# Attention and gated FFN on one core: VectorE takes the rests of q ahead of the next batch's normalising

**Profile.** How to read it: one execution, slowest core, us unless ns; L and a number is a source line. 1 busy time by engine, 2 the same in 40 slices (tenths; PEclk the granted TensorE clock), 3 DMA queues, 4 the chain that set the end, 5 groups by cost and what they waited for, 6 DMA issues and landing times. The chain is left out here.

```text
span 6182.7 us, 105638 instructions
## 1 busy us (share of the span) xinstructions
PE 5425.4 (88%) x24252; PEld 2301.0 (37%) x24652; DVE 5257.8 (85%) x8691; ACT 4840.9 (78%) x8370; POOL 3589.5 (58%) x7156
## 2 busy tenths in 40 slices
PE   7786688999998998989999999899998998968887
PEld 4443233333333333333333333333333333325665
DVE  6665889999998999999999999999999999946665
ACT  3343888999997998989999999899998998943333
POOL 2222666667775676766667776666676676632221
PEclk9888899999999999999999999999999999988998
DMA  4433111111111111111111111111111111113332
GB/s 141 159 137 127 51 44 44 53 52 54 50 52 47 49 52 46 50 48 49 53 51 54 52 50 54 45 53 51 54 52 49 48 50 49 44 51 114 113 112 75
DMA packets 397969, 398.56 MB, mean 64 GB/s; under 512 B 206320, under 2 KB 273904, under 8 KB 397296
## 3 DMA queue, kind: packets, MB, share of 16 engines
q1 hardware_dynamic: 397296, 391.50, 20.3%
HBM read 288.36 MB, written 102.24 MB: 63 GB/s over the span
## 5 line engine op out<-in xcount | busy, mean ns | idle before, releaser
L956 ACT ACTIVATE sign_out<-Z,tneg 128x1024 bf16<-128x1024 f32 x2816 | 3209.9, 1141 | 187.8 <-DVE Z L1104 159.0
L1254 PE MATMUL ps_m<-PR,v_in 128*64 128x512 f32 x4096 | 2115.1, 613 | 0.0
L811 POOL TENSOR_SCALAR Y<-Z,y_scale,y_bias 128x1024 f32<-128x1024 f32 x1024 | 1363.1, 1339 | 201.4 <-issue 182.4
L1104 DVE TENSOR_SCALAR_CACHE_REDUCE Z<-ps_s,shift_in 128x1024 f32<-128x1024 f32 x1024 | 1276.4, 1280 | 195.0 <-PE ps_s L1221 126.9
L979 ACT ACTIVATE PR<-ps_d 128x512 f32<-128x512 f32 x2048 | 1216.6, 594 | 250.1 <-PE ps_d L1243 208.0
L1115 DVE MAX8 cand<-Y 128x8 f32<-128x1024 f32 x1024 | 1232.5, 1213 | 0.0
L1219 PE MATMUL ps_s<-ka,qa 128*128 128x512 bf16 x1921 | 748.4, 390 | 421.6 <-DVE Z L1104 380.5
L1110 DVE TENSOR_SCALAR Y<-Y 128x1024 int32<-128x1024 int32 x1024 | 843.6, 824 | 17.1 <-POOL Y L811 17.1
L1240 PE MATMUL ps_d<-qb,kb 128*128 128x512 bf16 x2048 | 777.7, 380 | 40.7 <-issue 40.6
L1243 PEld LDWEIGHTS ps_d<-identb,M 128*128 128x128 bf16 x8192 | 630.6, 98 | 486.4 <-issue 3.5
L1221 PE MATMUL ps_s<-kb,qb 128*128 128x512 bf16 x2048 | 792.5, 387 | 8.0 <-issue 1.7
(11 more groups left out here) (193 smaller groups left out, 5756.4 us busy)
## 6 DMA issues: line engine op xcount, KB each, us to landing
qa<-q_parts SPq DMA_DIRECT2D x512, 128.0 KB
ka<-k_parts SPq DMA_DIRECT2D x256, 128.0 KB
ka<-k_parts SPq DMA_DIRECT2D x512, 64.0 KB
qb<-q_parts SPq DMA_DIRECT2D x256, 128.0 KB
kb<-k_parts SPq DMA_DIRECT2D x512, 64.0 KB
q_parts<-p_qp SPq DMA_DIRECT2D x16, 1536.0 KB, 5.2
k_parts<-p_kp SPq DMA_DIRECT2D x16, 1536.0 KB, 5.2
att<-oT SPq DMA_DIRECT2D x256, 66.0 KB
```

What stands on the lines that cost most here:

```text
L811: nc.gpsimd.tensor_scalar(Y[t % YRING][:, :], zo[:, t, :], y_scale[:, t:t + 1], y_bias[:, t:t + 1], ALU.mult, ALU.add).then_inc(y_ready, 1)
L956: nc.scalar.activation(sign_out[t % 2][:, :], source[:, t, :], ACT.Sign, bias=at[:, t:t + 1], scale=BELOW, accum_out=acc[r][:, t:t + 1]).t ...
L1104: nc.vector.tensor_scalar(zn[:, t, :], ps_s[t % 2][:, :], shift_in[old][:, t:t + 1], None, ALU.add, ALU.max, accum_out=top[:, t:t + 1]).th ...
L1254: nc.tensor.matmul(ps_m[nh * COLS:(nh + 1) * COLS, :], v_in[par][:, t, :], PR[j % PRING][:, :], start=(t == 0), stop=(t == T - 1)).then_in ...
```

**Starting point.**

| what | before |
|---|---|
| median of three runs (lowest, highest) | 6183.07 us (6176.97, 6184.27) |
| the profiled execution: its time, its span | 6184.49 us, 6182.7 us |
| granted PE clock, mean of the span | 0.956 |
| busy: PE, DVE, ACT, POOL | 5425.4, 5257.8, 4840.9, 3589.5 us |
| last DVE instruction of the first stage | at 572.68 us |
| one round of the first stage, from PE's first q product (326.84 us) to the next (362.88 us) | 36.04 us |

**Task.**

```python
n = layernorm(x)
q, k, v = n @ Wq + bq, n @ Wk + bk, n @ Wv + bv      # 8 heads of 32
s = q @ k.T / sqrt(32)                               # per batch and head
s = where(s < 512th largest of its row, -1e9, s)
x = x + (softmax(s) @ v) @ Wo + bo
h = layernorm(x)                                     # then a gated FFN
xr, xk = mixes of h with the row before it (mu_r, mu_k)
out = x + sigmoid(xr @ W_r.T) * (square(relu(xk @ W_k.T)) @ W_v.T)
```

**Patch.** In DVE's round the calls of `q_left` for the four banks now come ahead of `normalise`; before they came behind it. No instruction is added, taken away or altered, and no wait.

```diff
                     last.then_inc(v_taken, 1)
 
-                if do_x:
-                    normalise(b + 1, old)
                 if do_p:
                     for u in range(U):
                         q_left(u)
+                if do_x:
+                    normalise(b + 1, old)
                 if do_t:
                     dve.wait_ge(s_done, b - 1)
```

**Effect.** Faster: a run takes 1.3% less time than it did.

The changed kernel takes 6097.26 us (median of four runs, 6092.58 to 6101.62), the kernel before beside it 6182.09 us. The ratio is 0.9865, with a 95% interval of 0.9853 to 0.9877: about 85 us less. Predicted were 6083 us, 100 us less than the 6183.07 us from which the prediction started.

The account below looks back on a forecast made before the run. TensorE sets the first stage's round, almost always multiplying or held up by other engines. 14 rounds x 7.2 us = 101 us off the kernel before (6183.07 us) gave 6083 us, range 6066 to 6108.

Parts of the forecast that it names:

- The main cause: First stage: TensorE stands 5.8 us before the k product, then runs 6.7 us at clock 0.53; rests first leave about 1 us.
- The delay of the normalising: DVE's normalising begins inside GpSimd's subtraction, waits for 337.7 and ends near 340.0 as before: 2 us of delay absorbed.
- the two exclude each other: DVE's normalising and GpSimd's subtraction seem to exclude each other: one of eight instructions takes 4041 ns, the middle one 404.
- the case that GpSimd's subtraction holds up q's rests too: DVE's rests of q also wait for GpSimd's subtraction: a round still gains 5.5 us, kernel 6106 us; no separate chance given.
- The rival view of the gain: Follow-up rival: gain is VectorE's own round, which lost 1.85 us to inverse roots, some 3.6 to GpSimd; no chance given.
- The size of the sum: First stage: 14 rounds x 7.2 us = 101 us, with nothing later in the program changed.
- The saving of a round: First stage: TensorE starts turning normalised rows at about 340.2 in place of 347.8, so a round loses about 7.2 us.
- Round 1: First stage: not set apart in the prediction; the 7.2 us saving was said to hold in 14 rounds.
- the case that the normalising pays its 4 us anew: DVE's normalising again pays its 4 us: a round still gains 5.5 us, kernel 6106 us; no separate chance given.
- its strongest way to a slower kernel: Normalising ends at 342 or later, TensorE's clock drops: 14 rounds gain 5, lose 15 us or so, about 6320; slower 0.02.
- the first round has no such hold: First round of the first stage: no hold before the k product, so it is left out of the 14 rounds that gain.

**Why the prediction was right, and where its sizes were off.**

**The main cause held.** The kernel became faster because TensorE no longer stands in front of its k product while VectorE normalises, and no longer makes the products behind that standing at a low clock. The prediction said so: TensorE, which sets the round, stood ahead of its k product for rests of q that VectorE took only behind its normalising, and then ran slowly; with the rests first it would make both first k products at once and stand about 1 us for the normalised rows. The change took the 5.8 us of standing down to 1.15 us and brought the granted clock of rounds 2 to 14 from 0.89 to 1.00. These rounds fell from 35.18 to 28.40 us on average, 13 x 6.78 = 88.1 us, and that is where the gain lies. With the old order of VectorE, and 92 products that nobody reads to keep TensorE busy through its hold, the clock stayed at 1.00 and a round took 33.03 us: 2.15 us of the 6.78 are the clock's and 4.63 us the standing's.

**The delay of the normalising was free in rounds 2 to 14, as predicted.** The normalising was said to begin 2 us later and to end at the same distance behind GpSimd's subtraction, as a wait inside it absorbs the delay. Counted from its round's first q product, it begins at 8.46 us in place of 6.64 us and ends at 12.96 us in place of 12.94 us. In one round of the changed kernel it begins at 293.59 us, inside GpSimd's subtraction (291.61 to 295.68 us), and ends at 298.09 us; one of its instructions takes 2243 ns in place of 4041 ns, and the other seven about 400 ns. With GpSimd's subtraction moved ahead of its inverse roots, none of 128 such instructions took over 416 ns, so the long one comes from the meeting with GpSimd: the two exclude each other. The Trainium skill, page "SBUF — State Buffer", section "Who interferes with whom", states this: a VectorE instruction in a mode that uses two ports, such as a tensor_scalar may be in, and a GpSimd instruction want the same port pair, and whichever starts second is blocked until the other ends. The trace agrees on the blocking, with 4041 and 2243 ns against 402 ns; in which mode the instruction ran, no run shows. The same section states that a VectorE instruction with at most one SBUF input outside those modes isn't blocked; here the trace agrees as well, as a rest of q that ran within GpSimd's subtraction took 0.75 us, like any other (the 64 rests of the changed kernel took 741 to 752 ns). So the case that GpSimd's subtraction holds up q's rests too, which the prediction had allowed for, did not come.

**The rival view of the gain fell.** It might have come from VectorE's shorter round. With two rests ahead of the normalising and two behind it, VectorE ran the full length of GpSimd's subtraction again (one instruction of 4052 ns) and was busy 23.8 us a round, as before the change, but the round stayed at 28.6 us, and the kernel took 6091.09 us. What counts is that the rests that the first two k products need come first. With the other two behind the normalising, rounds 0 and 1 took 24.25 and 28.58 us, each later round to the fourteenth 0.23 us more than with all four ahead, and the first stage ended 8.2 us earlier: the full swap costs something in the first rounds that it need not cost.

**The size of the sum failed in three terms.** The prediction was 14 rounds of 7.2 us, 101 us, and nothing elsewhere; the profiled executions show 82.8 us.

- *The saving of a round.* It was read from a single round of 36.04 us. That was among the longest: before the change the rounds took about 36.0, 35.1 and 34.6 us by turns, since the clock came back sooner or later behind the hold (0.86 in the longest, 0.90 in the others), and their mean was 35.18 us. The saving was 6.78 us a round and not 7.2, which makes 5.5 us over 13 rounds. The sum doesn't follow from the prediction's own times either: turning at 340.2 in place of 347.8 us is 7.6 us, which is what that one round lost (36.04 to 28.40 us). With 7.6 us the sum would have been 106 us and the miss larger, so that the smaller figure came nearer by luck.
- *Round 1.* It was counted as one of the 14 and saved 0.85 us, 6.4 us less than assumed. The normalising took 8.25 us there: its last instruction met GpSimd's next subtraction, that for q, and was held up a second time. TensorE stood 5.38 us and the clock fell. The prediction had the case that the normalising pays its 4 us anew, but gave it a gain of 5.5 us a round; the fall of the clock behind the new hold it had only in its strongest way to a slower kernel. Why it is round 1 is not tested. The trace shows that TensorE has no sums for the shift to make there, so that ScalarE is through with its middle part of q, and GpSimd begins its subtraction for q, earlier: 5.97 us behind the start of its subtraction for k, and not 6.38 us as in a later round.
- *Round 0.* The prediction said that the first round has no such hold and left it out. True of the old order, but not of the new one: the normalising, which was through at 23.2 us when it came first, now begins at 31.9 us, meets GpSimd's subtraction for q, and TensorE stands 4.54 us for it; the granted clock of the round is 0.94 in place of 1.00. The round went from 24.98 to 30.81 us, 5.83 us lost. With the old order in round 0 alone, the round took 24.3 us again and the others stayed.

5.5 + 6.4 + 5.8 us, and a start that was 0.4 us later, make the 18 us between 101 and 82.8 us. The prediction didn't reckon with GpSimd's subtraction for q at all, and that rounds 2 to 14 escaped it was luck: in the round of 293.59 us the last normalising instruction began at 297.7 us, and GpSimd at 297.99 us.

Round 0 on the timeline (start, length, engine, line), the normalising first in the kernel before and then in the changed one, with what it meets there:

```profile
20.49 2.68 DVE L284 TENSOR_SCALAR p_xn<-p_x,p_mv,p_rstd 128x256 f32<-128x256 f32 x8 [1.76 <-POOL p_rstd L246]
...
31.86 6.40 DVE L284 TENSOR_SCALAR p_xn<-p_x,p_mv,p_rstd 128x256 f32<-128x256 f32 x8
...
33.95 4.16 POOL L254 TENSOR_TENSOR p_qp<-p_qrest,p_qp 128x2048 bf16<-128x2048 f32 x1 [13.14 <-ACT p_qp L401]
...
38.41 1.48 PE L495 MATMUL p_tp<-p_ident,p_xn 128*128 128x128 f32 x8 [4.54 <-DVE p_xn L284]
```

The second collision in round 1 of the changed kernel, on the timeline, and its normalising instructions (ns least, median, most):

```profile
58.70 4.07 POOL L261 TENSOR_TENSOR p_kp<-p_krest,p_kp 128x2048 bf16<-128x2048 f32 x1
...
60.67 8.25 DVE L284 TENSOR_SCALAR p_xn<-p_x,p_mv,p_rstd 128x256 f32<-128x256 f32 x8
...
64.67 4.10 POOL L254 TENSOR_TENSOR p_qp<-p_qrest,p_qp 128x2048 bf16<-128x2048 f32 x1 [1.90 <-ACT p_qp L401]
...
69.07 1.94 PE L495 MATMUL p_tp<-p_ident,p_xn 128*128 128x128 f32 x8 [5.38 <-DVE p_xn L284]
```

```profile
L284 DVE TENSOR_SCALAR p_xn<-p_x,p_mv,p_rstd x8: 401/404/4142, 60.7 to 64.8; 128x256 f32<-128x256 f32 x8
```

GpSimd's first subtraction ends at 62.77 us and its second begins at 64.67 us; the eight normalising instructions do not fit between, and the last of them begins at 64.8 us and ends behind 68.77 us.

**What to carry to other kernels.**

Where one engine serves two customers in a fixed order, put first the piece that frees a buffer for the engine that sets the round, even if the other customer then starts later: ask first whether that delay falls into a wait which is there anyway. Take the saving of a round as a mean over several rounds, since the clock's recovery can differ from one to the next, and look at the first rounds by themselves, as the old order may have cost nothing there. A hold of the tensor engine can cost twice: the standing and the slow products behind it, here 4.63 and 2.15 us a round. And move no more than the piece that is waited for: two of the four rests ahead were enough here, and spared the first rounds their loss.

**What the runs showed of the hardware that had not been expected.**

- A hold of the same length doesn't always cost the clock. With 2.23 us of standing behind 64 products added to the old order to keep TensorE busy, the granted clock of a round was 1.00 in five of rounds 2 to 14 (33.0 us) and 0.95 in eight (34.7 us). With about 0.67 us of standing, behind 92 such products, it was 1.00 throughout; with the 1.15 us that the changed kernel is left with, also 1.00 in rounds 2 to 14.
- The steady rounds of the changed kernel escape a second collision narrowly: GpSimd's subtraction for q begins at 297.99 us, and the normalising ends at 298.09 us, its last instruction begun at 297.7 us. In round 1, where the last one began at 64.8 us and GpSimd at 64.67 us, that instruction took 4142 ns.
